# Sinkhorn and LSTM on one core: identity products in the late steps of the third pass, VectorE for bank 0

**Profiler page.** One profiled execution on the slowest core, in us unless ns is written; L12 is line 12 of the kernel. 1 busy time (PEld: TensorE's weight loads), 2 busy tenths in 40 slices (PEclk: granted clock), 3 DMA queues, 4 the chain that ended last, 5 costly groups with the idle time before them and its releaser, 6 DMA issues.

```text
span 1522.7 us, 32789 instructions
## 1 busy us (share of the span) xinstructions
PE 1422.3 (93%) x11677; PEld 980.5 (64%) x11677; DVE 972.6 (64%) x2423; ACT 615.0 (40%) x1657; POOL 241.8 (16%) x368
## 2 busy tenths in 40 slices
PE   3599999999879999999999999999999999669997
PEld 3544444444457777777788888888777777445664
DVE  7866666666667777775545545544477777565445
ACT  7811010101245555554433433333355555344444
POOL 0011111111212232110222221101111111111111
PEclk9899999999899999999999999999999999689999
DMA  5021111112588888877877777765599996556664
GB/s 235 11 82 41 55 46 50 54 42 62 224 325 302 303 300 305 310 282 277 296 264 280 286 263 281 259 226 198 203 308 325 311 323 219 187 186 220 237 239 151
DMA packets 96516, 326.33 MB, mean 214 GB/s; under 512 B 10974, under 2 KB 10982, under 8 KB 73312
## 3 DMA queue, kind: packets, MB, share of 16 engines
q1 hardware_dynamic: 94896, 315.93, 58.1%
q10 hardware_dynamic: 1584, 9.96, 1.6%
HBM read 175.66 MB, written 149.42 MB: 213 GB/s over the span
## 4 chain that ended last, share of the span: by engine, by line
PE 83%; DVE 9%; DMA 3%; ACT 3%; issue 1%; SPq 0%; POOL 0%; ACTq 0%; DVEq 0%; POOLq 0%
PE z L1477 28%; PE z L1402 11%; PE z L1414 10%; PE z L1465 7%; PE z L1466 7%; PE z L1460 7%; PE z L1616 4%; PE p_s L1454 2%; PE p_b L1454 2%; PE z L1558 2%; DVE gates L1106 2%; DVE gates L1108 1%; DVE w_raw L1101 1%; PE z L1473 1%; ACT turned L744 1%
## 5 line engine op out<-in xcount | busy, mean ns | idle before, releaser
L1477 PE MATMUL z<-weights,ht 128*128 128x512 f32 x1808 | 482.4, 411 | 8.4 <-DVE ht L1125 5.1
L1477 PEld LDWEIGHTS z<-weights,ht 128*128 128x128 f32 x1808 | 333.3, 194 | 108.6 <-DVE ht L1125 22.7
L807 ACT ACTIVATE gates<-z_old 128x384 f32<-128x384 f32 x256 | 132.3, 517 | 263.2 <-DVE z_old L1090 207.5
L1465 PE MATMUL z<-lows,xt 128*128 128x512 f32 x512 | 205.6, 402 | 0.0
L1466 PE MATMUL z<-weights,xt 128*128 128x512 f32 x512 | 200.1, 391 | 0.0
L1090 DVE TENSOR_TENSOR z_old<-z,z_old 128x512 f32<-128x512 f32 x128 | 81.8, 685 | 141.4 <-PE z L1477 141.1
L1402 PE MATMUL z<-k_part,u_parts 128*3 128x512 bf16 x2976 | 169.5, 379 | 2.0 <-ACT turned L744 2.0
L1414 PE MATMUL z<-turned,v_parts 128*3 128x512 bf16 x2976 | 169.2, 379 | 0.0
L812 ACT ACTIVATE gates<-cell 128x256 f32<-128x256 f32 x228 | 95.6, 419 | 94.5 <-DVE cell L1113 94.4
L670 POOL TENSOR_TENSOR g_new<-g_old,ht 128x512 f32<-128x512 f32 x48 | 62.3, 1299 | 441.8 <-PE z L1477 441.8
L1460 PE MATMUL z<-weights,xt 128*128 128x512 f32 x496 | 125.9, 396 | 2.7 <-DVE z_old L1083 2.7
(11 more groups left out here) (153 smaller groups left out, 1823.8 us busy)
## 6 DMA issues: line engine op xcount, KB each, us to landing
z_old<-z_scratch SPq DMA_DIRECT2D x82, 1024.0 KB, 4.9
z_scratch<-z_old SPq DMA_DIRECT2D x64, 1024.0 KB, 3.9
g_old<-g_scratch SPq DMA_DIRECT2D x82, 256.0 KB, 3.1
z_scratch<-w_raw SPq DMA_DIRECT2D x18, 1024.0 KB, 12.0
xt_scratch<-xt SPq DMA_DIRECT2D x32, 512.0 KB, 3.0
g_scratch<-g_new SPq DMA_DIRECT2D x50, 256.0 KB, 2.1
turned<-in_x_dram SPq DMA_DIRECT2D x8, 1024.0 KB, 12.0
e_step<-in_x_dram SPq DMA_DIRECT2D x32, 256.0 KB, 2.8
```

Source lines behind the costliest of these rows:

```text
L807: nc.scalar.activation(gates[:, b, 0:3, :], opened[:, 0:3, :], ACT.Sigmoid)
L1465: pe.matmul(z[:, b, :], xt_hi[:, j, k, :], columns(wx_lo, k, b), start=(k == 0), stop=False)
L1477: last = pe.matmul(z[:, b, :], ht[:, j, 2 * q + k, :], columns(wh_hi, 2 * q + k, b), start=(starts and q + k == 0), stop=(q + k == 2))
```

**Starting point.**

| what | us |
|---|---|
| median of 3 runs | 1523.86 |
| profiled execution, its own time | 1524.51 |
| span of its trace | 1522.7 |
| TensorE busy in the span | 1422.3 (93%) |
| VectorE busy | 972.6 (64%) |
| ScalarE busy | 615.0 (40%) |
| one add of the old sums, VectorE, 128x512 | 0.69 |
| one half of h, VectorE, 128x256 | 0.42 |
| first step of the late form in the third pass, its first turn of h | at 1295.79 |
| first product with the identity in the fourth pass | at 1372.66 |

**Reference program.**

```python
x = x + sinkhorn(x, fside_BxS_0, cond_1024)      # K = exp(-x / 0.1), 31 iterations, P = u * K * v
xz = jnp.einsum('ntd,dk->ntk', x, Wx) + b        # x is (2, 2048, 512), Wx and Wh are (512, 2048)
def step(carry, xz_t):
    prev_h, prev_c = carry
    z = xz_t + prev_h @ Wh
    ai, af, ao, ag = jnp.split(z, 4, axis=1)
    i, f, o, g = sigmoid(ai), sigmoid(af), sigmoid(ao), tanh(ag)
    next_c = f * prev_c + i * g
    next_h = o * tanh(next_c)
    return (next_h, next_c), next_h
# x = x + all next_h, from h = cond_1024 and c = 0; in float32
```

**Patch.** The last 8 steps of the third pass take the form of the fourth: TensorE puts the old sums into the banks by the identity. In these steps and in the fourth pass this holds for banks 1 to 3 alone; VectorE adds the old sums of bank 0, and its first product starts the bank anew. ScalarE opens bank 1 first, then 0, 2 and 3. The load of z into a buffer then waits for the gates in place of VectorE's adds.

```diff
@@ SyncE, third pass
-                            sp.wait_ge(third.pre_ready, 4 * s + 4)
+                            if s < LOWS:
+                                sp.wait_ge(third.pre_ready, 4 * s + 4)
+                            else:
+                                sp.wait_ge(third.gates_ready, 4 * s + 4)
...
@@ ScalarE
+                        def open_whole(ph, s, j, added):
+                            for b in (1, 0, 2, 3):
+                                if b == 0:
+                                    act.wait_ge(ph.pre_ready, added)
+                                    take_gates(ph, b, z_old[:, j, b, :, :])
+                                else:
+                                    act.wait_ge(ph.summed, 4 * s + b + 1)
+                                    take_gates(ph, b, z[:, b, :].rearrange("p (g j) -> p g j", g=4))
...
-                        def third_step(s, i, j, more=True):
-                            for b in range(HB):
-                                open_gates(third, s, j, b)
+                        def third_step(s, i, j, more=True, whole=False):
+                            if whole:
+                                open_whole(third, s, j, s + 3 * LOWS + 1)
+                            else:
+                                for b in range(HB):
+                                    open_gates(third, s, j, b)
...
                         def again_step(s, i, j):
-                            for b in range(HB):
-                                open_gates(again, s, j, b, HB)
+                            open_whole(again, s, j, s + 1)
@@ VectorE
+                        def add_first(ph, s, i, j):
+                            dve.wait_ge(ph.z_in[j], 16 * i + 16)
+                            dve.wait_ge(ph.summed, 4 * s + 1)
+                            dve.tensor_tensor(z_old[:, j, 0, :, :], bank(0), z_old[:, j, 0, :, :],
+                                              ALU.add).then_inc(ph.pre_ready, 1)
...
                         def third_step(s, i, j, summed, last=False, before=cell, again_y=None):
-                            for b in range(HB):
-                                add_aside(s, i, j, b)
+                            if isinstance(s, int) and s >= LOWS:
+                                add_first(third, s, i, j)
+                            else:
+                                for b in range(HB):
+                                    add_aside(s, i, j, b)
...
                         def again_step(s, i, j, last=False, before=cell):
+                            add_first(again, s, i, j)
...
@@ TensorE
                             def half(q, b, ks=range(2)):
-                                if free is not None and q == 0 and 0 in ks:
-                                    pe.wait_ge(ph.pre_ready, free + b + 1)
-                                recur(ph, j, q, b, starts=free is not None, ks=ks)
+                                recur(ph, j, q, b, starts=first_open and b == 0, ks=ks)
...
+                        def whole_step(ph, s, i, j, h_from, h_count, first_free, first_count, free, count):
+                            pe.wait_ge(ph.z_in[j], 16 * i + 16)
+                            for b in range(1, HB):
                                 if b == HB - 1:
-                                    turn_h(again, 0, h_from, h_count + 1)
-                                pe.wait_ge(gates_from, gates_count + b + 1)
+                                    turn_h(ph, 0, h_from, h_count + 1)
+                                pe.wait_ge(free, count + b + 1 - (b == 1 and free is ph.gates_ready))
                                 pe.matmul(z[:, b, :], ident[:], z_old[:, j, b, :, :].rearrange("p g j -> p (g j)"),
                                           start=True, stop=False)
-                            recur_all(again, s, j, lambda: turn_h(again, 1, h_from, h_count + 2))
...
+                            pe.wait_ge(first_free, first_count)
+                            recur_all(ph, s, j, lambda: turn_h(ph, 1, h_from, h_count + 2), True)
```

More of the change, by code:

```diff
@@ L798, in take_ht, with take_gates, open_gates @@
                             nc.scalar.copy(ht[:, j, pair(q), :], h_turn[q]).then_inc(first.ht_ready, 1)
[L800 to L806, removed]
+                        def take_gates(ph, b, opened):
                             nc.scalar.activation(gates[:, b, 0:3, :], opened[:, 0:3, :], ACT.Sigmoid)
                             nc.scalar.activation(gates[:, b, 3, :], opened[:, 3, :], ACT.Tanh).then_inc(ph.gates_ready, 1)
+                        def open_gates(ph, s, j, b):
+                            act.wait_ge(ph.pre_ready, HB * s + b + 1)
+                            take_gates(ph, b, (z_new if ph is third else z_old)[:, j, b, :, :])
+                        def open_whole(ph, s, j, added):
[6 more added lines that the diff above has]
+                                    take_gates(ph, b, z[:, b, :].rearrange("p (g j) -> p g j", g=4))
                         def squash(ph, s, q):
@@ L893, in _ @@
                         steps(act, 0, LOWS - 2, third_step)
-                        steps(act, LOWS - 2, L, lambda s, i, j: third_step(s, i, j, more=False))
+                        steps(act, LOWS - 2, LOWS, lambda s, i, j: third_step(s, i, j, more=False))
+                        steps(act, LOWS, L, lambda s, i, j: third_step(s, i, j, more=False, whole=True))
                         def again_step(s, i, j):
-                            for b in range(HB):
-                                open_gates(again, s, j, b, HB)
+                            open_whole(again, s, j, s + 1)
                             squash(again, s, 0)
@@ L1084, in add_bias, with add_old @@
                                               ALU.add).then_inc(first.pre_ready, 1)
-                        def add_old(ph, s, i, j, b, by_pe=0):
-                            if b == by_pe:
+                        def add_first(ph, s, i, j):
[3 more added lines that the diff above has]
+                                              ALU.add).then_inc(ph.pre_ready, 1)
+                        def add_old(ph, s, i, j, b):
+                            if b == 0:
                                 dve.wait_ge(ph.z_in[j], 16 * i + 16)
@@ L1257, in again_step @@
                         def again_step(s, i, j, last=False, before=cell):
+                            add_first(again, s, i, j)
+                            if before is c_start:
+                                dve.wait_ge(again.shifted, 16 * B)
                             scale_cell(again, s, 0, before)
@@ L1279, in _ @@
                         take_first(again, 1)
-                        dve.wait_ge(again.shifted, 16 * B)
                         again_step(0, 0, 0, before=c_start)
@@ L1480, in recur, with recur_all @@
                                 last.then_inc(ph.summed, 1)
-                        def recur_all(ph, s, j, turn_first, free=None):
+                        def recur_all(ph, s, j, turn_first, first_open=False):
                             def half(q, b, ks=range(2)):
-                                if free is not None and q == 0 and 0 in ks:
-                                    pe.wait_ge(ph.pre_ready, free + b + 1)
-                                recur(ph, j, q, b, starts=free is not None, ks=ks)
+                                recur(ph, j, q, b, starts=first_open and b == 0, ks=ks)
                             pe.wait_ge(ph.ht_ready, ht_count(s, 0))
@@ L1590, in _, with third_step @@
                         third_ahead(0, 0, second.pre_ready, 4 * L - 4, second.h_ready, 2 * L - 2)
-                        def third_step(s, i, j, low_ahead=True, free=None):
+                        def third_step(s, i, j, ahead=True):
                             recur_all(third, s, j, lambda: turn_h(third, 1, *((second.h_ready, 2 * L)
                                                                   if isinstance(s, int) and s == 0
-                                                                  else (third.h_ready, 2 * s))), free)
-                            if low_ahead:
+                                                                  else (third.h_ready, 2 * s))))
+                            if ahead:
                                 third_ahead(s + 1, 1 - j, third.pre_ready, 4 * s, third.h_ready, 2 * s)
-                            else:
-                                turn_h(third, 0, third.h_ready, 2 * s + 1)
                         third_step(0, 0, 0)
@@ L1604, in _ @@
                         third_step(LOWS - 2, LOWS // 2 - 1, 0)
[L1605 to L1612, removed]
+                        third_step(LOWS - 1, LOWS // 2 - 1, 1, ahead=False)
@@ new lines, in whole_step, with third_late, again_step @@
+                            recur_all(ph, s, j, lambda: turn_h(ph, 1, h_from, h_count + 2), True)
+                        def third_late(s, i, j):
```

(10 more changed lines are left out.)

**After the run.** The edit saved 1.8% of the run time.

The changed kernel takes 1497.01 us (median of 4 runs, 1495.93 to 1498.28); the kernel before took 1523.89 us in the runs beside it (1523.05 to 1527.23). The ratio is 0.9817, with a 95% interval of 0.9803 to 0.9830: 26.9 us faster. The time lies in the predicted range, 3 us under the predicted 1500 us.

A forecast was written before the change was run, and what follows sets the result against it. It took TensorE's matrix work and the chain from gates to the next difference to alternate. From 1524 us, savings of 16 + 3 + 7 = 26 us, less 2 us for uncovered waits, gave 1500 us, range 1493 to 1508.

The forecast's parts named there:

- the 0.68 that the prediction read: Last eight steps of the third pass: TensorE's granted clock is 0.68 of full, against 1.00 in the fourth pass.
- That the late steps would take on the fourth pass's step and clock: Last steps of the third pass: fourth-pass form brings its step and full clock; seven full steps save about 16 us.
- the two ends: Entries to the fourth pass, now at full clock, and to the late steps: perhaps 3 us more saved.
- That TensorE stood idle because VectorE must first add all four banks: Last eight steps of the third pass: TensorE stands 2.92 us each before the first h turn, awaiting VectorE's four adds.
- The part on bank 0: Both stages: one identity less saves up to 0.5 us, gates 0.2 us later; 0.3 us a step, 5 plus 2 us.
- The term that was mis-sized: Deduction from the summed saving: 2 us taken off for waits that the fewer products uncover.
- The way to a slower kernel: Fourth pass: the gap lowers the clock, 18 steps take 9.80 us, late steps gain nothing; 1562 us, slower 0.03.

**Why the prediction was right, and where a term was mis-sized.**

**The main cause is TensorE's clock in the last eight steps of the third pass.** The stretch of these eight steps, from the first turn of h in the first to that in the first step of the fourth pass, fell from 79.94 to 58.57 us. Before, TensorE waited 2.92 us before the first turn of h in each of them, and its granted clock over the stretch was 0.77, a mixture of the two levels (the 0.68 that the prediction read is one window of 10.8 us). With the old form left as it was and unread identity products put into that wait, the clock was 1.00, the stretch took 66.01 us and the kernel 1511.96 us in place of 1525.09 us. So 13.9 of the 21.4 us are the clock, net of what the added products cost. The one late step of the kernel before that ran wholly at 1.00 took 8.21 us, as a step with the unread products does (8.25 us), where the others took 9.64 to 10.77 us. The reverse agrees: the changed kernel without the identity products in the late steps, with less to do, needed 70.39 us at a clock of 0.78, and 1512.04 us in all. Counted in that order, the shorter chain alone gives 79.94 - 70.39 = 9.6 us at the low clock, and the products, by which the clock stays at 1.00, 70.39 - 58.57 = 11.8 us. So the clock is worth 11.8 to 13.9 us, depending on what is counted first: the larger part of the late steps' gain, and about half of the 26.9 us in all.

| late steps | stretch of 8, us | one step, us | clock |
|---|---|---|---|
| before | 79.94 | 9.99 | 0.77 |
| before, with unread products | 66.01 | 8.25 | 1.00 |
| old sums of all four banks by the identity | 61.23 | 7.65 | 1.00 |
| the change: bank 0 by VectorE, bank 1 opened first | 58.57 | 7.32 | 1.00 |
| the change without the late products | 70.39 | 8.80 | 0.78 |

The Trainium skill's page "TensorE: Matmul & The Clock Gate", section "Part 1: The HAM clock gate", states that the array runs at one of two rates, 1.2 or 2.4 GHz, and that the gate follows how busy it has been. The traces agree: 0.50 in a stretch of 1.6 us behind an idle time, 1.00 in the late steps where products fill the wait, and the 0.77 and 0.78 are averages over both.

**That the late steps would take on the fourth pass's step and clock** was right. The prediction put this at 16 us for seven steps and 3 us at the two ends. With the identity for all four banks, which is the form it spoke of, the stretch takes 61.23 us: 79.94 - 61.23 = 18.7 us. Of this the first seven steps, from the turn at 1295.79 to that at 1366.09 before, give 70.30 - 53.58 = 16.7 us. That is the predicted 16, though the two steps that the prediction set side by side, 9.80 and 7.69 us, give only 7 x 2.1 = 14.8; its 2.3 us a step fits the mean of all seven, 10.04 us. At the two ends the last late step gained, from 9.64 us to the next turn to 7.65 us in that form, and the first step of the fourth pass, from 9.34 to 8.82 us; the entry to the late steps gave nothing (8.26 us from turn to turn before, 8.29 us in that form).

**That TensorE stood idle because VectorE must first add all four banks** was only partly so. In the changed kernel without the late identity products three of the four adds are gone, and TensorE still waited 1.88 to 2.09 us before the turn in all but the first late step: about 1 us of the 2.92 us was the adds, the rest is the chain of gates, cell and h. At full clock, putting the identity for all four banks in the place of the adds is worth 66.01 - 61.23 = 4.8 us, 0.6 us a step.

**The part on bank 0** was right in its mechanism. One identity product less lets the turn start 0.47 us after h instead of 1.00 us, so 0.53 us is won; the gates come later, so that h starts 6.85 us after the turn before it instead of 6.69 us, and 0.16 us go back, where 0.2 us were estimated. The prediction counted 0.3 us a step; measured are 0.33 us in the late steps (61.23 - 58.57 over eight) and 0.36 us in the fourth pass (7.32 in place of 7.68 us, over sixteen steps). Only the first step of the fourth pass is longer with it, 9.09 against 8.82 us. In all the part is worth 8.0 us by the traces (61.23 - 58.57 = 2.7 and 146.64 - 141.28 = 5.4) and 9.1 us by the medians (1506.08 - 1497.01), where 7 us were predicted. It needs the changed order of ScalarE: with bank 0 opened first, ScalarE starts 0.26 to 0.34 us later in a step, and the kernel took 1506.27 us, as much as with the identity for all four banks (1506.08 us).

**The term that was mis-sized** is the 2 us taken off for waits that fewer products would uncover. The waits are there, but cost nothing more: in the changed kernel TensorE stands 0.21 to 0.36 us before the first turn of h in the late steps and the fourth pass, and 1.20 us in the first late step. Yet the 0.3 us a step was already counted with a turn that waits for h, and the turn of the first late step came 8.27 us after the one before it, against 8.26 us in the kernel before. The sum without the 2 us, 26 us, stands nearer to the measured 26.9 us than the 24 us predicted.

**The way to a slower kernel**, that one identity product less would lower the clock in the fourth pass too, did not come: in the fourth pass the gap before the first turn is 0.21 to 0.36 us, the granted clock is 1.00 in the steps looked at, and from its first turn to the end it is 0.98, as before.

**What to carry to other kernels.**

In a recurrence whose matmul engine must wait for the others, look at the granted clock of that stage before shortening the chain: here work that nobody reads bought back 13.9 us, more than the shorter chain did behind it (4.8 us, and 2.7 us by bank 0). If work can be moved to TensorE from a busier engine, it fills such waits with something useful; move it until the engine just waits for its next input, since beyond that a product is on the chain again (here the fourth identity product cost 0.33 to 0.36 us a step against an add on VectorE). And when one engine's work is split over two, the order in which the third takes the parts decides whether the split pays.

**What was not expected of the hardware.**

A stage where TensorE is busy throughout can still hold back its own turn: a step of the fourth pass showed it busy for 7.70 of 7.70 us, with the turn behind six identity instructions. After the change it is busy for 7.03 of 7.30 us: 0.67 us less work shortened the step by only 0.37 us, since the turn then waits for h. The Trainium skill's page "Trainium Kernel Development and Optimization", section "Performance Expectations", warns that matmul busy time is a bad metric for how close a kernel is to roofline, because matmuls are pipelined. The warning fits the late steps, though no run here isolates pipelining: with the unread products TensorE was busy for 63.27 of 66.01 us, in part with work that nobody needs.

Idle times well under those of the kernel before already cost the clock: without the late identity products, 1.88 to 2.09 us before the first turn, with another 0.57 to 0.66 us before the products with Wh, left the mean clock at 0.69 to 0.81 in four windows of about a step each. The gap of 0.34 us that the unread products leave did not. One gap alone does not settle it: the late step of the kernel before that ran wholly at 1.00 had waits of 2.92 us ahead of its first turn and ahead of the next one.

That the opening order of the banks undoes the part on bank 0 was also more than expected. Where 0.25 us a step were expected, with bank 0 first a step grew by 0.28 us in the fourth pass (7.60 against 7.32 us over sixteen steps) and by 0.34 us in the late steps, where ScalarE had started sooner behind VectorE's add (0.39 us) than in the fourth pass (0.47 us).
